# Setup made earlier, a reordered gated layer and weights loaded ahead in a five-layer tower

### What does this kernel compute?

```python
h = 2 * Re(einsum("chn,hnl->chl", C * B, exp(log(dA) * arange(256))))      # S4: dA from log_dt, A; 8 x 256 x 256
# gated layer on layernorm(h), 2048 rows of 256, 8 sequences of 256
xc, z = split(x @ W_in, 2)                     # 512 + 512
xc = layernorm(silu(causal_conv4(xc))) * ln_gamma + ln_beta
xp = xc @ W_xproj                              # 1 + 16 + 16 columns
delta = clip(softplus(xp[..., :1]), 1e-6, 10);  Bm, Cm = xp[..., 1:17], xp[..., 17:]
A = -clip(softplus(A_param), 0.1, 10)          # 512 x 16
decay = clip(exp(delta[..., None] * A), 1e-6, 1)
y = xc * einsum("bsn,bsin->bsi", Bm * Cm, decay) + xc * D
h = h + y * silu(z) @ W_out
h = h + mixture_of_8(layernorm(h))             # argmax route; gelu(t @ w1[e] + b1[e]) @ w2[e] + b2[e], times its probability
h = h + causal_attention(layernorm(h))         # 16 heads of 16, rotary
h = h + mixture_of_8_with_capacity(layernorm(h))   # 256 rows per expert, second choice, else a fallback layer
```

### What was edited?

S4. The last of the five doublings of `v` moves into the block of the products, in 8 pieces of 16 groups, each ahead of the `cw` products of its half. In the block of the powers, GpSimd, ScalarE and TensorE now also make the gated layer's A, its scaled W_xproj and the two column sums, and their loads are issued there; A is stored to memory.

Gated layer. The row statistics are made in the batches' block, for 4 tiles first and for the other 12 after the first batch's convolution. Sixteen products that nothing reads stand before TensorE's wait for w_in. TensorE's turns back of a batch (`y_turn`), and ScalarE's copies of them (`y_out`), move from the end of the batch to the batch two later, between its turns and its W_in products. VectorE normalises one batch further ahead (`three_ahead`). The block for delta and B * C is gone: its work opens the block of the sums, with the column of delta first, the halves swapped by products with the identity, and ab's first arguments before the swap is done.

Weights. w1 of the first mixture is loaded during the sums, in two parts of 4 MB, into memory that the layer has used. In the first mixture TensorE no longer waits for the stored rows, and 10 unread products stand where 14 did (in both mixtures). In attention the three loads of its weights are issued by ScalarE's queue, h arrives in a first part of 2 tiles and not 4, and 4 of the 9 w2 of the second mixture follow w1; some of attention's buffers lie in the room of the others.

```diff
--- before.py
+++ after.py
...
+LATER = 4
+WIDE = DC * FF + FC
...
     back(0, 0, 0)
+    then()
     with eng.Fori(0, (items - 2) // 2) as i:
...
+
+    def three(t, par, turn, more=True):
+        back(t + 1, 1 - par, turn + par)
+        if more:
+            front(t + 3, 1 - par, turn + 1 + par)
+        late(t, par, turn)
+
+    front(0, 0, 0)
+    front(1, 1, 0)
+    back(0, 0, 0)
+    then()
+    front(2, 0, 1)
+    with eng.Fori(0, (items - 3) // 2) as i:
+        three(2 * i, 0, i)
+        three(2 * i + 1, 1, i)
+    for t in range(2 * ((items - 3) // 2), items - 1):
+        three(t, t % 2, t // 2, more=t + 3 < items)
     late(items - 1, (items - 1) % 2, (items - 1) // 2)
 
 
...
+def s4_kernel(nc, h, ident, log_dt, inv_a, a_imag, b_ri, x, gate_early, gate_sources):
...
-            s1 = sb("s1", [P, NG, NLO // 2])
-            t2 = sb("t2", [P, NG, NLO // 2])
+            s1 = sb("s1", [P, NG, NLO // 4])
+            t2 = sb("t2", [P, NG, NLO // 4])
...
+                    a_param, w_x, conv_w, gamma_col, beta_col, a_neg = gate_sources
+                    sp.dma_start(ap_[:], a_param).then_inc(gate_small, 16)
+                    sp.dma_start(wx[:], w_x.rearrange("(c p) n -> p c n", p=P)).then_inc(gate_small, 16)
+                    sp.dma_start(taps[:], conv_w.rearrange("(c p) o k -> p c (o k)", p=P)).then_inc(gate_small, 16)
+                    sp.dma_start(gb[:, 0, :], gamma_col).then_inc(gate_small, 16)
+                    sp.dma_start(gb[:, 1, :], beta_col).then_inc(gate_small, 16)
+                    sp.wait_ge(a_made, 1)
+                    sp.dma_start(a_neg.rearrange("(p c) -> p c", p=P), ap_[:]).then_inc(a_stored, 16)
...
+                    act.wait_ge(a_steps, 2)
+                    nc.scalar.activation(t1[:], t1[:], ACT.Exp).then_inc(a_steps, 1)
+                    act.wait_ge(a_steps, 3)
+                    nc.scalar.activation(t1[:], t1[:], ACT.Ln, bias=1.0).then_inc(a_steps, 1)
+                    act.wait_ge(gate_small, 80)
+                    for m in range(IC):
+                        nc.scalar.activation(gwx[:, m], wx[:, m], ACT.Copy, scale=gb[:, 0, m:m + 1]).then_inc(gate_loaded, 1)
+                    act.wait_ge(sums_made, 1)
+                    nc.scalar.copy(c1c0[:], r_ps[:, :, 0:XP]).then_inc(gate_loaded, 1)
...
+
+                    pool.wait_ge(masked, 5)
+                    pool.wait_ge(gate_small, 80)
+                    nc.gpsimd.tensor_scalar(t1[:], ap_[:], 0.0, -2.0, op0=ALU.max, op1=ALU.mult).then_inc(a_steps, 1)
+                    for k in range(2):
+                        nc.gpsimd.tensor_copy(gbs[:, k], spread(gb[:, k, :], 2, P)).then_inc(gb_spread, 1)
+                    nc.gpsimd.tensor_scalar(top[:], ap_[:], 0.0, None, op0=ALU.max).then_inc(gb_spread, 1)
+                    pool.wait_ge(a_steps, 1)
+                    nc.gpsimd.tensor_tensor(t1[:], t1[:], ap_[:], ALU.add).then_inc(a_steps, 1)
...
+                    pool.wait_ge(gb_spread, 3)
+                    pool.wait_ge(a_steps, 4)
+                    nc.gpsimd.tensor_tensor(ap_[:], top[:], t1[:], ALU.add).then_inc(gb_spread, 1)
+                    pool.wait_ge(gb_spread, 4)
+                    nc.gpsimd.tensor_scalar(ap_[:], ap_[:], 0.1, 10.0, op0=ALU.max, op1=ALU.min).then_inc(gb_spread, 1)
+                    pool.wait_ge(gb_spread, 5)
+                    nc.gpsimd.tensor_scalar(ap_[:], ap_[:], -1.0, None, op0=ALU.mult).then_inc(a_made, 1)
...
+                    pe.wait_ge(gate_small, 80)
+                    pe.wait_ge(gb_spread, 2)
+                    for k in range(2):
+                        for m in range(IC):
+                            last = nc.tensor.matmul(r_ps[:, k, 0:XP], gbs[:, k, m], wx[:, m], start=m == 0, stop=m == IC - 1)
+                    last.then_inc(sums_made, 1)
...
-                    for k in range(5):
+                    for k in range(4):
                         double(dve, v, made, one, total, s1, t2, v_re, v_im, 1 << k, k)
...
+
+                    def last_doubling(t, gs):
+                        dr, di = spread(d_re[:, 4, gs], 2, m), spread(d_im[:, 4, gs], 2, m)
+                        low_r, low_i = v_re[:, gs, 0:m], v_im[:, gs, 0:m]
+                        new_r, new_i = v_re[:, gs, m:], v_im[:, gs, m:]
+                        v.tensor_tensor(s1[:], low_r, dr, ALU.mult).then_inc(steps, 1)
+                        v.tensor_tensor(t2[:], low_i, di, ALU.mult).then_inc(steps, 1)
+                        v.tensor_tensor(new_i, low_r, di, ALU.mult).then_inc(steps, 1)
+                        dve.wait_ge(steps, STEPS * t + 3)
+                        v.tensor_tensor(new_r, s1[:], t2[:], ALU.subtract).then_inc(steps, 1)
+                        dve.wait_ge(steps, STEPS * t + 4)
+                        v.tensor_tensor(s1[:], low_i, dr, ALU.mult).then_inc(steps, 1)
+                        dve.wait_ge(steps, STEPS * t + 5)
+                        v.tensor_tensor(new_i, new_i, s1[:], ALU.add).then_inc(v_ready, 1)
+
                     with dve.Fori(0, NQ) as q:
                         for hf in range(2):
-
+                            g = q * GC + hf * (NG // 2)
+                            last_doubling(2 * q + hf, bass.ds(g, GC))
+                            dve.wait_ge(v_ready, 2 * q + hf + 1)
                             dve.wait_ge(mm_done, 2 * q + hf + 1)
...
@@ -510,79 +602,45 @@
...
-    made = sem("stats_made")
-    with nc.Block() as block:
-
...
-
...
         g_row = sb("g_row", [P, DI])
...
-        products = ctx.enter_context(ExitStack())
-        sb, ps, sem = memory(nc, products, "gate_products")
-        raw = sb("raw", [P, NT, XP])
...
             z_ps = ps("z_ps", [P, TPB, DI])
             y_ps = ps("y_ps", [P, TPB, DI])
             r_ps = ps("r_ps", [P, TPB, 64])
-            mean, rstd = row_stats(nc, ctx2, "ln0", h)
+            rows_six, (r_sum, r_diff, r_var, r_root, mean, rstd), var_ready, root_ready = stats_tables(nc, ctx2, "ln0")
+            PARTS = (slice(0, 2 * TPB), slice(2 * TPB, NT))
...
                     sp.dma_start(wi[:], w_in.rearrange("(c p) n -> p c n", p=P)).then_inc(w1_sem, 16)
-                    sp.dma_start(ap_[:], a_param).then_inc(small_loaded, 16)
-                    sp.dma_start(wx[:], w_x.rearrange("(c p) n -> p c n", p=P)).then_inc(small_loaded, 16)
-                    sp.dma_start(taps[:], conv_w.rearrange("(c p) o k -> p c (o k)", p=P)).then_inc(small_loaded, 16)
-                    sp.dma_start(gb[:, 0, :], gamma_col).then_inc(small_loaded, 16)
-                    sp.dma_start(gb[:, 1, :], beta_col).then_inc(small_loaded, 16)
                     for row, src in ((g_row, gamma), (b_row, beta), (d_row, d_param)):
                         sp.dma_start(row[:], src.partition_broadcast(P)).then_inc(rows_loaded, 16)
                     sp.dma_start(wo[:], w_out.rearrange("(c p) n -> p c n", p=P)).then_inc(rows_loaded, 16)
 
-                    sp.wait_ge(a_made, 1)
-                    sp.dma_start(a_neg.rearrange("(p c) -> p c", p=P), ap_[:]).then_inc(a_stored, 16)
                     sp.wait_ge(a_stored, 16)
-                    sp.dma_start(ab[:], a_neg.partition_broadcast(P)).then_inc(a_loaded, 16)
+                    sp.dma_start(ab, a_neg.partition_broadcast(P)).then_inc(a_loaded, 16)
...
                 def _(pool):
-                    nc.gpsimd.memset(ones[:], 1.0).then_inc(ones_made, 1)
                     for par in range(2):
-                        nc.gpsimd.memset(xpad[:, par, :, 0:KW - 1], 0.0).then_inc(ones_made, 1)
...
-                    pool.wait_ge(small_loaded, 80)
-                    pool.wait_ge(ones_made, 1)
-                    for k in range(2):
-                        nc.gpsimd.tensor_copy(gbs[:, k], spread(gb[:, k, :], 2, P)).then_inc(ones_made, 1)
+                        nc.gpsimd.memset(xpad[:, par, :, 0:KW - 1], 0.0).then_inc(cleared, 1)
...
-                    act.wait_ge(small_loaded, 80)
-                    nc.scalar.activation(t1[:], ap_[:], ACT.Abs).then_inc(a_steps, 1)
-                    act.wait_ge(a_steps, 1)
-                    nc.scalar.activation(t1[:], t1[:], ACT.Exp, scale=-1.0).then_inc(a_steps, 1)
-                    act.wait_ge(a_steps, 2)
-                    nc.scalar.activation(t1[:], t1[:], ACT.Ln, bias=1.0).then_inc(a_steps, 1)
+                    def root(n):
+                        act.wait_ge(var_ready, n + 1)
+                        nc.scalar.activation(r_root[:, PARTS[n]], r_var[:, PARTS[n]], ACT.Sqrt).then_inc(root_ready, 1)
+
+                    root(0)
...
                         nc.scalar.copy(xt[:, par], t_ps[:]).then_inc(xt_ready, 1)
+                        if not first_two(b):
+                            y_out(b - 2)
...
-                    def late(b, par, turn):
+                    def y_out(b):
                         for k in range(TPB):
                             act.wait_ge(y_turned, upto(b, TPB, k + 1))
```

(154 more changed lines are left out.)

170 lines of the change are left out of this document (77 added, 93 removed).

### What does the profiler show before the change?

The page is one execution under the profiler, slowest core; times in us unless marked ns, Lnnn a source line. Parts: engine busy times, 40 slices in busy tenths (PEclk is TensorE's granted clock), DMA queues, the critical chain, the costliest instruction groups (busy, mean ns, idle before and its releaser), DMA issues. The chain is left out here.

```text
span 1188.6 us, 21067 instructions
## 1 busy us (share of the span) xinstructions
PE 953.2 (80%) x7840; PEld 699.2 (59%) x7840; DVE 639.0 (54%) x1202; ACT 447.9 (38%) x791; POOL 185.4 (16%) x265
## 2 busy tenths in 40 slices
PE   1039749882999997699999488889899764999997
PEld 1039746651444444499999345555555443999996
DVE  6976435666999995334433254444444345433331
ACT  1026414335888883133333123333333330333331
POOL 1500000000000000122222312222222101222221
PEclk9569969895999999699999799999999986999999
DMA  1000060000111015511111460000000037011110
GB/s 45 0 1 1 0 227 1 0 0 5 37 36 71 35 71 206 239 37 36 33 30 25 140 288 1 1 1 0 0 0 0 2 154 294 28 32 34 37 34 3
DMA packets 18976, 64.89 MB, mean 55 GB/s; under 512 B 6141, under 2 KB 10495, under 8 KB 13920
## 3 DMA queue, kind: packets, MB, share of 16 engines
q1 hardware_dynamic: 14112, 49.31, 11.0%
q0 software_dynamic: 4512, 10.46, 3.1%
q10 hardware_dynamic: 288, 4.26, 0.8%
HBM read 55.39 MB, written 10.45 MB: 55 GB/s over the span
## 5 line engine op out<-in xcount | busy, mean ns | idle before, releaser
L984 PE MATMUL gatec_s_ps<-gatec_e,gatec_diag 64*64 64x512 f32 x1024 | 119.1, 604 | 22.2 <-DVE gatec_diag L896 22.2
L947 ACT ACTIVATE gatec_e<-gatec_e 128x2048 f32<-128x2048 f32 x64 | 120.1, 1908 | 23.9 <-DVE gatec_e L888 23.4
L1427 ACT ACTIVATE moe1c_hid<-moe1c_h_ps,moe1c_wa 128x128 f32<-128x128 f32 x192 | 54.8, 368 | 141.3 <-PE moe1c_h_ps L1518 141.3
L1427 ACT ACTIVATE moe0c_hid<-moe0c_h_ps,moe0c_wa 128x128 f32<-128x128 f32 x184 | 52.5, 368 | 131.1 <-PE moe0c_h_ps L1518 131.1
L454 PE MATMUL s4b_prod<-s4b_vd,s4b_cw 128*64 128x64 f32 x1024 | 60.6, 226 | 50.2 <-DVE s4b_cw L419 50.2
L1518 PEld LDWEIGHTS moe1c_h_ps<-moe1c_xt,moe1c_wa 128*128 128x128 f32 x768 | 91.0, 195 | 2.8 <-issue 1.6
L1518 PE MATMUL moe1c_h_ps<-moe1c_xt,moe1c_wa 128*128 128x128 f32 x768 | 91.4, 278 | 1.2 <-DVE moe1c_xt L1372 1.2
L454 PEld LDWEIGHTS s4b_prod<-s4b_vd,s4b_cw 128*64 128x64 f32 x1024 | 60.4, 141 | 50.5 <-ACT s4b_vd L430 50.5
L1763 DVE TENSOR_REDUCE attn_qk<-attn_s_ps 128x4 f32<-128x512 f32 x64 | 58.4, 955 | 58.8 <-PE attn_s_ps L1947 58.8
L1518 PEld LDWEIGHTS moe0c_h_ps<-moe0c_xt,moe0c_wa 128*128 128x128 f32 x736 | 87.3, 195 | 2.7 <-issue 1.6
L1518 PE MATMUL moe0c_h_ps<-moe0c_xt,moe0c_wa 128*128 128x128 f32 x736 | 87.7, 278 | 1.2 <-DVE moe0c_xt L1372 1.2
(11 more groups left out here) (433 smaller groups left out, 1608.0 us busy)
## 6 DMA issues: line engine op xcount, KB each, us to landing
tower_w_all<-f_w SPq DMA_DIRECT2D x9, 1028.0 KB, 16.8
moe_w_all<-f_w SPq DMA_DIRECT2D x9, 1024.0 KB, 22.7
moe_w_all<-f_w SPq DMA_DIRECT2D x8, 1028.0 KB, 13.1
room<-f_w SPq DMA_DIRECT2D x8, 1024.0 KB, 4.8
rows<-tower_h ACTq DMA_DIRECT2D x2, 2080.0 KB, 12.6
gate_ab<-a_neg SPq DMA_DIRECT2D x1, 4096.0 KB, 12.3
tower_h<-h_mid SPq DMA_DIRECT2D x1, 1536.0 KB, 10.6
moe_b_all<-f_b SPq DMA_DIRECT2D x1, 1152.0 KB, 6.9
```

Of the source, the lines that this page charges most:

```text
L947: nc.scalar.activation(part, part, ACT.Exp).then_inc(e_ready, 1)
L984: last = mm(s_ps[par][to, r, cols], lhs[of], rhs[of, cols], start=start, stop=stop)
L1427: nc.scalar.activation(hid[:, par, m], h_ps[par][:, m], gelu, bias=wa[:, par, DC * FF + m:DC * FF + m + 1]).then_inc(hid_ready, 1)
```

### What were the times without the change?

| | before |
|---|---|
| time, median of 3 runs | 1186.83 us (1186.06 to 1189.88) |
| time of the profiled execution | 1190.7 us |
| its span | 1188.6 us |
| TensorE busy, weight loads busy | 953.2 us (80%), 699.2 us (59%) |
| VectorE, ScalarE, GpSimd busy | 639.0 us (54%), 447.9 us (38%), 185.4 us (16%) |
| row statistics of the gated layer begin | 144.85 us |
| memory traffic | 64.89 MB, 55 GB/s over the span |

### Did it help?

Change in run time: -4.0%.

After: 1140.59 us, median of 4 runs (1139.68 to 1141.65). Before, on the same chip: 1187.76 us, median of 4. The ratio is 0.960, interval 0.9579 to 0.9621: faster, by some 47 us.

What follows compares the result with a forecast made beforehand. The prediction took TensorE's waits between stages as one serial path: 11 + 16 + 4 + 6 + 8 + 2 + 3 = 50 us off 1186.8 gives 1137, set a little higher at 1140 us, range 1128 to 1156.

Steps and rivals of the forecast that it cites:

- S4, forecast 11 us: Ahead of S4's products: only one eighth of the last doubling, 2.6 us, stands ahead instead of 13.9; 11 us less.
- Gated layer's start, forecast 14 us and 2: Gated layer: first transposes about 7 us after the statistics begin, 14 us less; 2 more for first products at lower clock.
- The turns in TensorE's gaps, forecast 4 us: Gated layer's batches: turns placed in TensorE's gaps take 4 us off.
- The statistics split in two, for which the forecast only went 3 us above its sum: Gated layer: statistics now inside the first batches, with the tails, put the forecast at 1140 us, above the summed 1137.
- From there to the first sum, forecast 6: First sum, after 22.18 us idle: loses the DMA swap, a stage switch and part of the softplus chain; 6 us.
- First mixture, forecast 8: Mixture 0: with 8 MB of weights loaded earlier, the store and first gather are alone; 8 us less.
- Attention, forecast 2: Attention's start: h no longer queues behind the layer's weights; 2 us less.
- Second mixture, forecast 3: Mixture 1: first gather, 6.19 us against a median of 3.0, has 4 MB fewer behind it; 3 us less.
- The way to a slower time: Whole kernel: denser work gets TensorE a lower clock; 6% stretch costs 57 us, giving 1194 us; chance of slower 0.02.

### Why was the prediction right on the total, and which of its steps were off?

The main cause of the measured 47 us is that TensorE no longer waits ahead of the stages: its idle time fell from 235.4 to 184.3 us, while its busy time stayed (953.2 and 955.2 us). Four places carry it: 10.1 us ahead of S4's first product, 16.3 ahead of the gated layer's first transposes, 16.2 through its batches up to the first sum over the states, 7.4 ahead of the first mixture's up products. Undoing a part alone put its time back where it was taken: S4's last doubling made ahead of the products again 10.8 us, the setup made late 7.4, TensorE's turns back at the end of their batch 8.6 or more, w1 loaded when the mixture begins 7.6. That the total forecast, 1140 us, was met to a microsecond is in part luck: gains missed in attention and the second mixture were made up for in the batches.

S4, forecast 11 us from one piece of 2.6 us in place of a doubling of 13.9: 10.1, and 10.8 with the doubling put back. The piece did take 2.6 us, six operations of 0.43 us; an eighth of the doubling's length would have been 1.7, so the estimate rightly had short operations cost more than their share. The pieces cost the products nothing, 60.3 us busy against 60.57, though VectorE's busy time in the same length of stretch rose to 50.84 us.

Gated layer's start, forecast 14 us and 2 from a higher clock of the first products: the transposes came 16.3 us earlier in their stage, and the first W_in products took 3.72 us and not 5.45. Only w_in's load remains ahead of the transposes, TensorE waits 0.50 us for it behind its unread products, and 4.5 us stand between the start of the statistics and the transposes where 7 were forecast. With the setup made late they are 11.8, and with the statistics of all 16 tiles first 8.8.

The turns in TensorE's gaps, forecast 4 us: this term was mis-sized. Putting them back at the end of each batch cost 8.6 us or more, with TensorE waiting for ScalarE's copies in each of the 8 batches, 10.9 us in place of 5.1, and 4.2 in place of 0.8 for the convolved rows. The forecast had no row for its 4 us; what the move gives is the length of the waits that the turns now fill. VectorE's lead of one batch more, which came with it, was not undone.

The statistics split in two, for which the forecast only went 3 us above its sum, together with the tails: it stands in the way more than it helps. With the statistics of all 16 tiles first, the transposes began 4.65 us later but the first sum came 4.5 us earlier, 110.8 us after the start of the statistics, where five executions with the split, the changed kernel's and those of four kernels with this layer unchanged, took 113.0 to 115.6. The second part keeps VectorE from the third batch and TensorE idles 3.35 us in all five; in two of them, the changed kernel's among them, its clock then is lower and the 16 products take 6.2 to 6.4 us and not 3.7. The square root in between also brings table loads of 1.28 us into the loop. From first transposes to the batches' last product the change still gained 9.0 us.

From there to the first sum, forecast 6: 7.2, as the one idle stretch of 22.18 us became 9.45 and 4.31 with 1.3 us of products between. This is read from the two traces; no run put the swap by DMA or the block of its own back.

First mixture, forecast 8: 7.4, and 7.6 by the run with w1 loaded late. With w1 late the store of the rows lands in 13.2 us, with w1 early in 6.4; the first gather gets faster as well. Its first products lost about 1 us at a lower clock (6.39 us and not 5.44).

Attention, forecast 2: missed, it gave nothing (-0.2). That h would no longer queue behind the weights was right: its first part landed 2.8 us after the stage's first load, where it took 8.2. The step that failed took h for the last thing to arrive. The rotary table of 32 KB, issued third on ScalarE's queue, landed 8.1 us after its issue (4.5 before, ahead of h on SyncE's queue); VectorE waits for it before it normalises, and TensorE before 8 unread products of 3.5 us, so that the transposes start no earlier. Holding w1 back behind the weights changed none of this (8.3 us). What is left beside the table is h's second part of 1792 KB and the weights ahead of it, 1024 KB; that it shares the engines with these is argued and not shown. The Trainium skill, page "DMA: Bandwidth & Descriptors", section "Issuing engines are not separate DMA queues", says that DMAs run on the same 16 engines whoever starts them and interleave there; the trace agrees so far as the other queue freed h but made the table land after 8.1 us and not 4.5.

Second mixture, forecast 3: 1.1 at the first normalised rows, 0.1 at the last scatter. The gather itself did come down by 2.7 us, from 6.2 to 3.5 up to the normalised rows. But the routing ahead of it took 1.7 us more, at a lower granted clock (its first 8 products 1.94 us and not 1.07), which the forecast had at nothing, and another 1.0 us was lost between the first rows and the last scatter.

The way to a slower time, a lower clock granted everywhere, did not come. Over the span the profiled executions have 0.918 and 0.951 of full speed, but the clock differs between runs of one kernel: 0.918 to 0.943 before, 0.933 to 0.951 after. TensorE's busy time stayed, so a higher clock is not what brought the 47 us.

Not settled: undoing the four parts cost 25.4, 12.3, 13.4 and 10.9 us by the medians, 62 in all, more than the whole change gave, and 53.3 by the spans of the profiled executions. Of these 53.3, 15.7 were lost at the start of attention with the doubling ahead of the products, because the rotary table landed 21.6 us after its issue, beside w1's loads; holding w1 back as well returned 12.7 of them (29.9 us after the mixture's last up product and not 42.6). Another 2.9 each with the setup and with the turns late were lost in attention at a lower clock, and the kernel in which only w1 waits lost them too, so they belong to neither part. Some 32 us are left for the four parts, of the 49 between the two spans. The statistics no longer in a block of their own, the opening of the sums, VectorE's lead and the second mixture's first gather make up the rest, and are read from the two traces. In three kernels, those with the doubling ahead, with that and w1 held back, and with whole statistics, the issue of one load took 2.2 to 2.4 us where all others show 0.50; why it did was not found, nor why the same code is granted a lower clock in one execution and not in the next. No kernel was run with whole statistics and w1 held back together, which by these numbers could be faster than the changed one; that is argued and not shown.

### What carries over to other kernels?

Where TensorE is busy in the stages and idle between them, price each wait by the row that ends it, and look for the work that can stand before it; here five of six stages then came within 3 us of their forecast, and the sixth within 4.2. Work that is placed into an engine's gap is worth the wait that it fills and not its own length, and work that is split to start earlier must be priced where its second part lands, clock and table loads included. When loads go to another queue, ask what else moves bytes at that moment: the last and smallest of them can end up setting the start of the stage, and one wait for all loads together makes every engine wait for the last. Before a few microseconds in one trace are given a cause, look at the same stage in another execution of the same code: here it differed by up to 2.9 us with no edit to the stage.

### What did the runs show of the hardware that was not expected?

- A load of 32 KB on ScalarE's queue landed 7.6 to 8.6 us after its issue in six kernels, beside a load of 1792 KB on SyncE's queue, and 21.6 and 22.5 us after it in two, where its issue came 2.5 and 2.7 us after SyncE's queue had begun to issue 9 loads of 1028 KB (0.4 us in the four others that issue them at this place).
- The issue of a load of 768 KB on ScalarE's queue took 0.50 us in five kernels and 2.2 to 2.4 us in three. There it came 0.58 to 0.59 us after SyncE's first issue of the stage, elsewhere 0.28 to 0.29 us after it.
- The same code behind the same idle stretch is not always granted the same clock. Behind one of 3.35 us in an otherwise full loop, 11 us at a clock of 0.59 followed in the changed kernel, and 16 products took 6.37 us; in three other kernels with the same loop the clock of those 11 us was 0.85 to 0.87 and the products took 3.71 to 3.72. In attention, 20 us behind its first transposes, a stretch of 5 us had a clock of 1.00 in three kernels and 0.52 to 0.77 in five, with the same products ahead of it.
